# A cross-attention and ternary feed-forward kernel: new passes over the weights, an opening written out as lists of calls, fillers on PE

## Chip, cores and metric

One core of a Trainium2 chip. The metric is the device time of one execution in microseconds; before the change three runs took 662.36, 659.87 and 663.27 us, median 662.36.

## What is computed

The reference takes x (4 x 1024 x 512) and a context of the same shape. First an mLSTM-like attention with four heads of 128: queries are the layer-normed x, keys and values the context; gates come from small products of q, k and v, and the scores are weighted with decays from running sums and maxima of the gates. The heads are normalised, scaled by a weight and added to x. Then a feed-forward part with ternary weights and 8-bit activations:

```python
scale = 1.0 / jnp.clip(jnp.mean(jnp.abs(w)), 1e-05)
wq = jnp.clip(jnp.round(w * scale), -1.0, 1.0) / scale
...
gate = jax.nn.silu(_bitlinear(x, w_gate))
up = _bitlinear(x, w_up)
return _bitlinear(gate * up, w_down)
```

Each of the three weights has 512 x 2048 entries; the mean runs over a whole weight, so no entry can be rounded before all of that weight is read and summed. A bitlinear rounds its input rows to 127 steps of their largest entry. x plus attention plus feed-forward is the output.

## The kernel before

The sequence is cut into 8 groups g of 128 rows (NG), each with four batches b. The five engines' queues are written out by hand, one function per engine, and handshake over semaphores. A step `it` works on three groups at once: it prepares the coming group (statistics, transposes, scores: `x_stats`, `x_norm`, `transpose_xn`, `score`, `copy_qT`, `copy_scores`, then the gate rows of all four batches: `sum_gates`, `transpose_gates`, `forget_rows`, `exp_soft`, `log_soft`, `cumulate_rows`, `exp_rows`, `transpose_rows`, `copy_cols`), does the attention of the present one (`decay_argument`, `exp_decay`, `weigh`, `numerators`, `abs_sums`, `head_stats`, `head_scale`, `norm_heads`, `state_step`, `state_update`, `residual`) with its first gate-ups, and the rest of the feed-forward of the former one (`gate_up`, `silu`, `multiply`, `h_max`, `h_scale`, `round_h`, `transpose_h`, `down`, `result`). `exp_rows` writes the rows to memory and `spread_rows` reads them back broadcast to 128 partitions (`bc`). Steps -1, 0 and 1 are unrolled, steps 2 to 6 are a hardware loop, steps 7 to 9 are unrolled again; all run the same list `iteration`.

The weights are handled in the unrolled steps, in quarters of 128 x 2048: `weight_sum` (ACT, absolute sums, L837), `weight_total` (PE, L612) and `weight_scale` (DVE, L1244), `weight_divide` (ACT, times the factor plus a large constant that rounds, L847) and `weight_round` (DVE: subtract the constant and clip below, L1261, then clip above, L1264). The gate weight is staged in the space of the two other ternary weights, up and down in the feed-forward's working space FF, so w_down is loaded only when w_up is rounded. The first `gate_up` waits for eight rounded quarters and for all sums.

PE's transposes share one PSUM bank (TPB) and its attention products another (AT); each use waits for the evacuation of the one before, in an order that TP_ORDER and AT_ORDER number. An fp32 matmul shows as two records in the trace.

## Time and profile before

| | us |
|---|---|
| median of three runs | 662.36 |
| profiled execution | 657.75 |
| its span, first to last instruction | 655.9 |
| PE busy | 567.0 (86%) |
| DVE busy | 541.9 (83%) |
| ACT busy | 476.4 (73%) |
| POOL busy | 295.2 (45%) |

Times in the rows below count from the start of the span. PE is TensorE, ACT ScalarE, DVE VectorE, POOL GpSimd, SP the queue that issues most transfers. Busy times are sums over instructions that may overlap on PE; what an engine waited for stands in brackets behind a row.

### The profile page before, as it was taken

The numbers are of one execution on the slowest core, as the hardware profiler recorded it, in microseconds if no ns is written. First come the engines' busy times: TensorE is split into PE (matmuls) and PEld (weight loads), VectorE is DVE, ScalarE is ACT, GpSimd is POOL, SyncE is SP. The second block draws the span as 40 slices with busy tenths as digits, with TensorE's granted clock in tenths as the row PEclk, the third lists the DMA queues.
The fourth block names the chain that finished last, engine by engine and source line by source line (L and its number), as shares of the span: only waits on it lengthen the run. The fifth ranks groups of instructions, "written<-read, shape, count | busy, mean of one in ns | idle before, by whom it ended". The sixth has DMA issues, their size and how long they took to land. (4 is left out here: it accounts for less than half of the span.)

```text
span 655.9 us, 12646 instructions
## 1 busy us (share of the span) xinstructions
PE 567.0 (86%) x3566; PEld 365.2 (56%) x3566; DVE 541.9 (83%) x1442; ACT 476.4 (73%) x716; POOL 295.2 (45%) x475
## 2 busy tenths in 40 slices
PE   1825557799999999999999999999999998899995
PEld 0824444376566665576647656666557664455442
DVE  3149777998989898989899898989898889988763
ACT  1878776587858796788768785879678876855653
POOL 2012436544664546463564466454646346334200
PEclk9999999999999999999999999999999999999999
DMA  8944724101234102620252123410171041000001
GB/s 330 376 137 159 273 91 147 47 2 49 82 94 165 49 18 74 218 77 0 81 176 80 48 81 116 140 48 30 64 219 55 0 161 48 33 17 12 22 17 48
DMA packets 34208, 63.74 MB, mean 97 GB/s; under 512 B 2688, under 2 KB 19200, under 8 KB 31616
## 3 DMA queue, kind: packets, MB, share of 16 engines
q1 hardware_dynamic: 33600, 62.92, 28.0%
q10 hardware_dynamic: 576, 0.44, 0.3%
q8 instruction: 14, 0.23, 0.1%
q14 instruction: 18, 0.15, 0.1%
HBM read 54.84 MB, written 8.52 MB: 97 GB/s over the span
## 5 line engine op out<-in xcount | busy, mean ns | idle before, releaser
L573 PE MATMUL GU<-WQ,xqT 128*128 128x512 bf16 x1024 | 239.4, 381 | 6.6 <-DVE FF L1184 6.5
L573 PEld LDWEIGHTS GU<-WQ,xqT 128*128 128x128 bf16 x1024 | 97.2, 98 | 109.0 <-issue 6.5
L603 PE MATMUL ACC<-WQ,FF 128*128 128x512 bf16 x512 | 115.8, 379 | 2.9 <-ACT FF L829 2.9
L810 ACT ACTIVATE FF<-GU,cgu 128x512 f32<-128x512 f32 x128 | 86.7, 690 | 21.0 <-PE GU L573 19.3
L1184 DVE TENSOR_TENSOR FF<-FF,GU 128x512 f32<-128x512 f32 x128 | 85.1, 680 | 15.3 <-ACT FF L810 12.3
L603 PEld LDWEIGHTS ACC<-WQ,FF 128*128 128x128 bf16 x512 | 49.4, 98 | 59.3 <-ACT FF L829 3.7
L818 ACT ACTIVATE FF<-FF,magic,hs 128x1024 f32<-128x1024 f32 x64 | 79.2, 1242 | 3.1 <-DVE hs L1215 3.1
L776 ACT ACTIVATE work<-AT,pb 128x128 f32<-128x128 f32 x128 | 48.1, 455 | 15.8 <-POOL pb L1480 15.3
L520 PE MATMUL AT<-vext,CT 128*128 128x129 f32 x256 | 51.7, 295 | 4.7 <-ACT gate_parts L714 3.8
L1500 POOL TENSOR_TENSOR work<-work,norm_bc 128x512 f32<-128x512 f32 x32 | 41.8, 1306 | 23.8 <-ACT work L776 23.8
L1466 POOL TENSOR_SCALAR pb<-den 128x4 f32<-128x4 f32 x32 | 7.0, 218 | 98.7 <-DVE den L1122 98.7
L447 PE MATMUL TPB<-ident,xn 128*128 128x128 f32 x128 | 23.4, 313 | 28.4 <-DVE xn L996 12.5
L520 PEld LDWEIGHTS AT<-vext,CT 128*128 128x128 f32 x256 | 41.4, 204 | 9.0 <-issue 4.1
L1503 POOL TENSOR_TENSOR xin<-work,xin 128x512 f32 (+1 forms) x32 | 43.3, 1352 | 5.2 <-POOL work L1500 4.3
L588 PE MATMUL TPB<-ident,FF 128*128 128x128 bf16 x512 | 39.1, 219 | 7.3 <-DVE FF L1226 3.8
L522 PE MATMUL AT<-state,qw 128*128 128x129 f32 x224 | 43.3, 275 | 0.0
L1511 POOL TENSOR_SCALAR v<-mv 128x1 f32<-128x1 f32 x32 | 7.2, 226 | 79.4 <-DVE mv L1148 79.4
L588 PEld LDWEIGHTS TPB<-ident,FF 128*128 128x128 bf16 x512 | 32.6, 98 | 18.3 <-DVE FF L1226 4.7
L1423 POOL TENSOR_SCALAR va<-mv_a 128x1 f32<-128x1 f32 x32 | 6.3, 198 | 80.6 <-DVE mv_a L986 79.5
L537 PE MATMUL AT<-vext,ku 128*128 128x129 f32 x224 | 33.2, 293 | 9.1 <-ACT work L776 9.1
L1192 DVE TENSOR_REDUCE amax<-FF 128x1 f32<-128x1024 f32 x32 | 38.8, 1211 | 0.5 <-DVE state L1133 0.2
L1203 DVE TENSOR_REDUCE amax<-FF 128x1 f32<-128x1024 f32 x32 | 38.9, 1215 | 0.3
(117 smaller groups left out, 1201.4 us busy)
## 6 DMA issues: line engine op xcount, KB each, us to landing
bc<-gate_rows SPq DMA_DIRECT2D x32, 512.0 KB, 6.4
xin<-in_x SPq DMA_DIRECT2D x32, 256.0 KB, 2.8
kT<-in_ctx_t SPq DMA_DIRECT2D x8, 1024.0 KB, 4.8
vext<-in_ctx SPq DMA_DIRECT2D x32, 256.0 KB, 3.5
out<-FF SPq DMA_DIRECT2D x32, 256.0 KB, 2.3
WQ<-in_w_gate SPq DMA_DIRECT2D x4, 1024.0 KB, 13.0
FF<-in_w_up SPq DMA_DIRECT2D x4, 1024.0 KB, 15.5
FF<-in_w_down SPq DMA_DIRECT2D x4, 1024.0 KB, 4.7
```

Source lines behind the costliest of these rows:

```text
L520: last = nc.tensor.matmul(dst, CT[:, r, :], vext[:, b, k, :], start=True, stop=first(g))
L522: last = nc.tensor.matmul(dst, qw[:, r, :], state[:, r, :], start=False, stop=True)
L573: last = nc.tensor.matmul(dst, xqT[:, b, P * k:P * (k + 1)], w[:, k, 512 * j:512 * (j + 1)], start=(k == 0), stop=(k == KC - 1))
L588: last = nc.tensor.transpose(TP16[:, P * k:P * (k + 1)], transpose_low(h[:, b % 2, :], 8 * half + k), ident16[:, :])
L603: last = nc.tensor.matmul(ACC[:, :], hT[:, b % 2, P * k:P * (k + 1)], WD[:, k, :], start=(k == 0), stop=(k == JT - 1))
L776: last = nc.scalar.activation(work[:, b % 2, P * k:P * (k + 1)], AT[:, k // 2, VW * (k % 2):VW * (k % 2) + DH], ACT.Identity, bias=pb[:, 5 ...
L810: nc.scalar.activation(sg[:, j % 2, :], GU[:, 2 * (j % 2), :], ACT.Silu, scale=cgu[:, b, 0:1]).then_inc(silu_done, 1)
L818: nc.scalar.activation(h[:, b % 2, cut], h[:, b % 2, cut], ACT.Identity, bias=magic[:, 0:1], scale=hs[:, b % 2:b % 2 + 1]).then_inc(hq_rea ...
L1184: V.tensor_tensor(h[:, b % 2, 512 * j:512 * (j + 1)], sg[:, j % 2, :], GU[:, 2 * (j % 2) + 1, :], ALU.mult).then_inc(h_done, 1)
L1203: V.tensor_reduce(amax[:, 2:3], h[:, b % 2, 1024:2048], AX_X, ALU.max, apply_absolute_value=True).then_inc(dve_seq, 1)
L1500: G.tensor_tensor(work[:, b % 2, :], work[:, b % 2, :], norm_bc[:, :], ALU.mult).then_inc(pool_seq, 1)
L1503: G.tensor_tensor(xin[:, bass.ds(slot, 1), b, :], work[:, b % 2:b % 2 + 1, :], xin[:, bass.ds(slot, 1), b, :], ALU.add).then_inc(x1_ready, 1)
```

## The change

Steps -1, 0 and 1 are replaced by a function `opening` on each engine, a list of calls for groups 0, 1 and 2 up to the point where step 2 begins; OPENING_TP and OPENING_AT number the uses of the two banks in it. The decays and the loop, with its order, stay. On PE the list holds 131 fillers, products of the constant `ones` (fp32, 128 columns) into a PSUM bank that is not in use (`keep_warm`). The weights get new passes: a lift (times the factor plus the constant, on POOL or DVE), then either a sign of the lifted value minus the constant (ACT) or the former clip pair (DVE). w_gate is done by clips (two of its lifts on POOL, two on DVE), w_up and w_down by lifts on POOL and signs. The sums write their unused output to SBUF and no longer to PSUM. w_down's quarters are staged partly in the space of the gate weight's staging, and each load waits for one quarter. The wait for all three constants is split, and the zeroing of the state moves from DVE to POOL.

The core of the diff (in this order: staging, SP, PE, ACT, DVE, POOL):

```diff
+        def staged(m, c):
+            if m == 0:
+                return early[:, 2048 * c:2048 * (c + 1)]
+            if m == 2 and c < 2:
+                return early[:, 2048 * (2 + c):2048 * (3 + c)]
+            c = c if m == 1 else 3 if c == 2 else 1
+            return FF[:, 2048 * c:2048 * (c + 1)]
...
-            def load_quarter(m, src, c):
+            def load_quarter(m, c):
                 if m == 2:
-                    sp.wait_ge(w_ready, 4 + c + 1)
+                    sp.wait_ge(w_done[(2, 3, 7, 5)[c]], 1)
...
+                sp.dma_start(staged(m, c), (w_gate, w_up, w_down)[m][:, c, :]).then_inc(w_in[4 * m + c], 16)
...
+                load_x(0, 0)
+                load_x(0, 1)
+                load_k(0)
+                load_x(0, 2)
+                load_x(0, 3)
+                load_quarter(0, 0)
+                load_quarter(0, 1)
+                load_quarter(0, 2)
+                load_x(1, 0)
+                load_quarter(0, 3)
+                load_quarter(1, 1)
+                load_x(1, 1)
+                load_quarter(1, 0)
+                load_x(1, 2)
+                load_v(0, 0)
+                spread_rows(0, 0)
+                spread_rows(0, 1)
+                load_quarter(1, 2)
+                load_v(0, 1)
+                spread_rows(0, 2)
+                load_quarter(1, 3)
...
-                    pe.wait_ge(w_ready, 8)
-                    pe.wait_ge(wsum, 12)
+                    for i in range(8):
+                        pe.wait_ge(w_done[i], 1)
...
+            def keep_warm(n):
+                for _ in range(n):
+                    nc.tensor.matmul(GU[:, 3, 0:P], ones[:, :], ones[:, :], start=True, stop=True)
...
+                keep_warm(13)
+                transpose_xn(0, 0)
+                keep_warm(9)
+                score(0, 0)
+                transpose_xn(0, 1)
+                keep_warm(1)
+                transpose_xn(0, 2)
+                score(0, 1)
+                transpose_xn(0, 3)
+                keep_warm(2)
+                score(0, 2)
+                keep_warm(2)
+                score(0, 3)
+                keep_warm(4)
+                transpose_gates(0)
+                keep_warm(15)
+                weight_total(0)
+                keep_warm(3)
+                transpose_rows(0)
+                keep_warm(26)
+                numerators(0, 0)
+                keep_warm(18)
+                state_step(0, 0)
+                weight_total(1)
+                keep_warm(2)
+                numerators(0, 1)
+                transpose_xn(1, 0)
+                keep_warm(32)
+                state_step(0, 1)
+                transpose_xq(0, 0)
+                keep_warm(4)
+                numerators(0, 2)
+                gate_up(0, 0, 0)
+                gate_up(0, 0, 1)
+                state_step(0, 2)
+                transpose_xq(0, 1)
+                numerators(0, 3)
+                gate_up(0, 0, 2)
+                transpose_xn(1, 1)
+                weight_total(2)
+                transpose_xn(1, 2)
+                gate_up(0, 0, 3)
...
-            def weight_divide(m, c):
-                if c == 0:
-                    act.wait_ge(w_scaled, m + 1)
-                act.wait_ge(wsum, 4 * (m + 1))
-                cut = slice(2048 * c, 2048 * (c + 1))
-                nc.scalar.activation(stage[m][:, cut], stage[m][:, cut], ACT.Identity, bias=magic[:, 0:1],
-                                     scale=w_factor[:, m:m + 1]).then_inc(w_rounded, 1)
...
+                spare = xqT[:, :, :].rearrange("p b e -> p (b e)")
...
+                nc.scalar.activation(spare, staged(m, c), ACT.Abs,
+                                     accum_out=asum[:, m, c:c + 1]).then_inc(wsum[m], 1)
...
+            def weight_sign(m, c):
+                act.wait_ge(w_lifted[4 * m + c], 1)
...
+                nc.scalar.activation(ternary(m, c), staged(m, c), ACT.Sign,
+                                     bias=magic[:, 1:2]).then_inc(w_done[4 * m + c], 1)
...
+                copy_qT(0, 0)
+                copy_qT(0, 1)
+                copy_scores(0, 0)
+                copy_qT(0, 2)
+                weight_sum(0, 0)
+                copy_scores(0, 1)
+                copy_qT(0, 3)
+                weight_sum(0, 1)
+                copy_scores(0, 2)
+                weight_sum(0, 2)
+                copy_scores(0, 3)
+                exp_soft(0)
+                log_soft(0)
+                weight_sum(0, 3)
+                exp_rows(0)
+                weight_sum(1, 0)
+                exp_decay(0, 0)
+                weight_sum(1, 1)
+                exp_decay(0, 1)
+                abs_sums(0, 0)
+                weight_sum(1, 2)
+                norm_heads(0, 0)
+                weight_sum(1, 3)
+                copy_qT(1, 0)
+                abs_sums(0, 1)
+                weight_sign(1, 2)
+                weight_sum(2, 0)
+                weight_sign(1, 3)
+                norm_heads(0, 1)
+                round_x(0, 0)
+                exp_decay(0, 2)
+                weight_sum(2, 1)
+                weight_sign(1, 0)
+                abs_sums(0, 2)
+                weight_sign(1, 1)
+                copy_xqT(0, 0)
+                exp_decay(0, 3)
+                silu(0, 0, 0)
+                norm_heads(0, 2)
+                silu(0, 0, 1)
+                round_x(0, 1)
+                weight_sum(2, 2)
+                copy_xqT(0, 1)
+                abs_sums(0, 3)
+                weight_sum(2, 3)
...
+                round_h(0, 0, 0)
+                weight_sign(2, 0)
+                silu(0, 2, 0)
+                weight_sign(2, 2)
...
-            def weight_round(m, c):
-                cut = slice(2048 * c, 2048 * (c + 1))
-                dve.wait_ge(w_rounded, 4 * m + c + 1)
-                V.tensor_scalar(WQ[:, m, cut], stage[m][:, cut], MAGIC, -1.0, ALU.subtract, ALU.max).then_inc(dve_seq, 1)
-                s = count.next()
-                dve.wait_ge(dve_seq, s)
-                V.tensor_scalar(WQ[:, m, cut], WQ[:, m, cut], 1.0, None, ALU.min).then_inc(w_ready, 1)
...
+            def weight_lift(m, c):
+                V.tensor_scalar(staged(m, c), staged(m, c), w_factor[:, m:m + 1], MAGIC, ALU.mult, ALU.add).then_inc(w_lifted[4 * m + c], 1)
...
+                V.tensor_scalar(ternary(m, c), staged(m, c), MAGIC, -1.0, ALU.subtract, ALU.max).then_inc(dve_seq, 1)
...
+                V.tensor_scalar(ternary(m, c), ternary(m, c), 1.0, None, ALU.min).then_inc(w_done[4 * m + c], 1)
...
+                x_stats(0, 0, 0)
+                x_norm(0, 0, 0)
+                x_stats(0, 1, 0)
+                x_norm(0, 1, 0)
+                x_stats(0, 2, 0)
+                x_stats(0, 3, 0)
+                x_norm(0, 2, 0)
+                x_norm(0, 3, 0)
+                x_stats(1, 0, 1)
+                sum_gates(0)
+                forget_rows(0)
+                cumulate_rows(0)
+                weight_scale(0)
+                x_stats(1, 1, 1)
+                x_stats(1, 2, 1)
+                copy_cols(0)
+                weight_clip(0, 3)
+                keep_floor(0)
+                keep_decay(0, 0)
+                decay_argument(0, 0)
+                weigh(0, 0)
+                keep_decay(0, 1)
+                decay_argument(0, 1)
+                weight_lift(0, 1)
+                head_stats(0, 0)
+                weight_clip(0, 2)
+                keep_decay(0, 2)
+                x_norm(1, 0, 1)
+                weigh(0, 1)
+                weight_clip(0, 1)
+                state_update(0, 0)
+                weight_scale(1)
+                weight_lift(0, 0)
+                x1_stats(0, 0, 0)
+                head_stats(0, 1)
+                x1_scale(0, 0, 0)
+                x_stats(1, 3, 1)
+                weight_clip(0, 0)
+                decay_argument(0, 2)
+                weigh(0, 2)
+                state_update(0, 1)
+                keep_decay(0, 3)
+                x_stats(2, 0, 2)
+                head_stats(0, 2)
+                decay_argument(0, 3)
+                x1_stats(0, 1, 0)
+                x_norm(1, 1, 1)
+                x1_scale(0, 1, 0)
+                multiply(0, 0, 0)
...
+                forget_rows(1)
+                cumulate_rows(1)
+                multiply(0, 1, 1)
+                state_update(0, 3)
+                h_scale(0, 0)
+                multiply(0, 1, 2)
+                multiply(0, 1, 3)
...
-            dve.wait_ge(const_in, 16 * 3)
+            dve.wait_ge(gate_w_in, 16)
...
+                x_rstd(0, 0)
+                x_rstd(0, 1)
+                x_rstd(0, 2)
+                x_rstd(0, 3)
+                weight_lift(0, 2)
+                weight_lift(0, 3)
+                x_rstd(1, 0)
+                weigh_q(0, 0)
+                weigh_keys(0, 0)
+                fade_state(0, 1)
+                weigh_q(0, 1)
+                weigh_keys(0, 1)
+                head_scale(0, 0)
+                x_rstd(1, 1)
+                residual(0, 0, 0)
+                weigh_q(0, 2)
+                fade_state(0, 2)
+                weight_lift(1, 2)
+                x1_rstd(0, 0)
+                weigh_q(0, 3)
+                weight_lift(1, 3)
+                x_rstd(1, 2)
+                head_scale(0, 1)
+                weight_lift(1, 0)
+                weight_lift(1, 1)
+                residual(0, 1, 0)
+                head_scale(0, 2)
...
+            G.memset(state[:, :, :], 0.0)
```

## Rows read from the trace of the kernel before

**Rows 1.** Busy time by stage: start:end, length, then PE, PEld, DVE, ACT, POOL, granted clock, DMA.
```profile
12.45:48.99 36.54, 20.61 (x90) 18.62 (x90) 11.68 (x34) 28.34 (x38) 4.74 (x11) 1.00 0.72 274
48.99:105.30 56.31, 30.65 (x129) 27.17 (x130) 43.26 (x106) 44.43 (x54) 21.02 (x28) 1.00 0.45 159
105.30:131.00 25.70, 20.08 (x104) 10.23 (x103) 22.87 (x69) 14.33 (x26) 16.13 (x27) 1.00 0.34 113
131.00:202.00 71.00, 68.12 (x453) 43.83 (x453) 64.20 (x175) 54.65 (x87) 38.48 (x60) 1.00 0.22 72
```

**Rows 2.** Timeline of PE: start, duration, line, operation, records [idle before, releaser].
```profile
16.54 0.66 PE L463 MATMUL AT<-qT,kT 128*128 128x136 f32 x2
...
77.08 2.06 PE L537 MATMUL AT<-vext,ku 128*128 128x129 f32 x8 [3.94 <-ACT work L776]
...
105.30 5.29 PE L573 MATMUL GU<-WQ,xqT 128*128 128x512 bf16 x16
...
111.65 1.13 PE L537 MATMUL AT<-vext,ku 128*128 128x129 f32 x8 [0.78 <-ACT work L776]
...
202.04 0.66 PE L447 MATMUL TPB<-ident,xn 128*128 128x128 f32 x4 [0.69 <-ACT xqT L798]
```

**Rows 3.** Timeline of ACT, same columns.
```profile
36.49 0.19 ACT L714 ACTIVATE gate_parts<-AT 128x32 f32<-128x32 f32 x1
...
43.95 0.33 ACTq L746 DMA_DIRECT2D gate_rows<-bc_rows  x1
44.39 1.88 ACT L837 ACTIVATE GU<-FF 128x2048 f32<-128x2048 f32 x1 [0.47 <-ACT bc_rows L743]
...
48.40 6.06 ACT L847 ACTIVATE WQ<-WQ,magic,w_factor 128x2048 f32<-128x2048 f32 x3
...
56.82 0.62 ACT L753 ACTIVATE CT<-CT 128x512 f32<-128x512 f32 x1
...
105.55 0.17 ACT L763 ACTIVATE sum_abs<-AT 128x4 f32<-128x4 f32 x1 [0.55 <-PE AT L520]
...
110.00 1.51 ACT L776 ACTIVATE work<-AT,pb 128x128 f32<-128x128 f32 x4 [0.73 <-POOL pb L1480]
```

**Rows 4.** Timeline of DVE, same columns.
```profile
9.76 0.69 DVE L983 BATCH_NORM_STATS2 st_a<-xin 128x6 f32<-128x512 f32 x1 [0.78 <-DVE qT L1390]
...
50.51 1.23 DVE L1261 TENSOR_SCALAR WQ<-WQ 128x2048 bf16<-128x2048 f32 x1 [0.74 <-ACT WQ L847]
...
52.49 1.23 DVE L1261 TENSOR_SCALAR WQ<-WQ 128x2048 bf16<-128x2048 f32 x1
...
54.97 1.13 DVE L1091 SCALAR_TENSOR_TENSOR CT<-bc,cols,mask 128x128 f32<-128x128 f32 x4
...
60.30 0.69 DVE L1104 TENSOR_TENSOR CT<-CT,scores 128x512 f32<-128x512 f32 x1
...
64.18 2.06 DVE L1261 TENSOR_SCALAR WQ<-FF 128x2048 bf16<-128x2048 f32 x1
```

**Rows 5.** Landing of first x, first keys, first w_gate quarter, first rows broadcast.
```profile
DMA to landing us min/median/max: 3.1/3.2/3.3
...
DMA to landing us min/median/max: 7.6/7.6/7.6
...
DMA to landing us min/median/max: 10.0/10.0/10.0
...
DMA to landing us min/median/max: 4.4/4.4/4.4
```

**Rows 6.** Timeline of SP, issue of the first rows broadcast.
```profile
45.54 1.83 SPq L354 DMA_DIRECT2D bc<-gate_rows  x4
```

**Rows 7.** Timeline of POOL, same columns.
```profile
1.93 0.29 POOL L1565 CAST ident<-ident 128x128 bf16<-128x128 f32 x1
...
10.89 0.19 POOL L1423 TENSOR_SCALAR va<-mv_a 128x1 f32<-128x1 f32 x1 [8.67 <-DVE mv_a L986]
...
77.02 1.27 POOL L1500 TENSOR_TENSOR work<-work,norm_bc 128x512 f32<-128x512 f32 x1 [0.61 <-ACT work L776]
```

More of the change, by code:

```diff
@@ L402, in iteration @@
                 load_v(now, 2)
-                if step == -1:
-                    load_weights(0, w_gate)
                 load_v(now, 3)
@@ L682, in _ @@
+            pe.wait_ge(pool_const, 1)
+            opening()
             with pe.Fori(FULL, FULL_END) as it:
@@ L962, in _ @@
+            act.dma_start(CT[:, 0, 0:3 * KC * 8], gate_w).then_inc(gate_w_in, 16)
+            act.dma_start(bias_col[:, :], gate_b).then_inc(gate_b_in, 16)
+            act.dma_start(norm_bc[:, :], norm_w.rearrange("h d -> (h d)").partition_broadcast(P)).then_inc(norm_w_in, 16)
             act.wait_ge(dve_const, 1)
-            for it in range(-1, FULL):
-                iteration(it)
+            opening()
             with act.Fori(FULL, FULL_END) as it:
@@ L1399, in _ @@
                 dve.sem_inc(o_out[r], 16)
-            dve.wait_ge(pool_const, 1)
-            for it in range(-1, FULL):
-                iteration(it)
+            opening()
             with dve.Fori(FULL, FULL_END) as it:
@@ L1565, in _ @@
             G.tensor_copy(ident16[:, :], ident[:, :]).then_inc(pool_const, 1)
+            G.memset(state[:, :, :], 0.0)
+            G.memset(vext[:, :, :, DH:VW], 1.0).then_inc(state_zero, 1)
             count.n = 4
-            for it in range(-1, FULL):
-                iteration(it)
+            opening()
             with pool.Fori(FULL, FULL_END) as it:
```

452 lines of the change are left out of this document (324 added, 128 removed), and 10 rows, old and new, of tables (OPENING_AT, OPENING_TP).

## Prediction, made before the result was known

> **What bounds the kernel now.** I read the busy time by stage first, then the timeline of each engine up to the loop, then the landing times. From 131.00 to 202.00, an iteration like those of the loop, PE is busy 68.1 of 71.0 us, DVE 64.2, ACT 54.7: PE is the bound, and the diff leaves that order alone. The opening is another matter: PE is busy 20.6 of the 36.5 us to 48.99, 30.7 of the next 56.3, 20.1 of the next 25.7 [rows 1]. The step that the loop begins with (it = 2) starts on PE at 202.04 [rows 2]; all after that, 655.9 - 202.04 = 453.9 us, is not edited. So the whole question is how far the 202.04 moves.
>
> PE's first gate_up starts at 105.30; call it G. From G to 202.04 are 96.7 us, of which PE is busy 20.1 + 68.1 = 88.2 [rows 1, 2]: that stretch is nearly full, and G is late because two chains come late. ACT spends 6.06 us on end in dividing w_gate's quarters just when the first decays are due, and DVE is at its rounding passes: the broadcast of the first rows is issued at 45.54 and lands 4.4 us later, near 49.9, yet its decay argument starts only at 54.97, and the scores are weighted at 60.30 [rows 3 to 6]. Then each group of heads needs some 6 us from its row sums to its normalised heads (105.55 to 110.00 + 1.51) [rows 3].
>
> TensorE's granted clock reads 1.00 in every stage [rows 1], but a state step takes 2.06 us at 77.08 and 1.13 at 111.65 [rows 2]. So before G PE ran at the lower of its two levels (1.2 GHz), and the dense work from 105.30 on brought it to 2.4.
>
> **The change, part by part.**
>
> *Start.* DVE no longer waits for all three constants. Its first statistics start at 9.76 today [rows 4]; the first x lands 3.1 us after its issue at 0.8, and the small gate_w, issued at the same time, is taken to land with it, so 4.1 is possible: 5.7 us earlier. Today 6.8 us lie from there to the first score (16.54) [rows 2], 0.9 of them a transpose that now comes later: first score near 10. The keys land by 1.8 + 7.6 = 9.4, w_gate's first quarter by 3.2 + 10 = 13.2, no later than wanted [rows 5]. The zeroing of the state moves to POOL, which has nothing to do before 10.9 [rows 7].
>
> *Passes.* Today: 12 sums (1.88) and 12 divides (2.02) on ACT, about 47 us; 12 rounding pairs on DVE at 1.98 (50.51 to 52.49), 24 us [rows 3, 4]. After: the same sums, 8 signs on ACT in place of 12 divides; 2 lifts and 4 clip pairs on DVE; 10 lifts on POOL. A sign is not in the trace: between the sum's pass, 1.88, and the divide's 2.02; I take 2.0. A DVE lift I take as the first pass of a pair, 1.2 (at most the contended one, 2.06; a gain is excluded, since today DVE does no such pass). ACT: 47 to 39; DVE: 24 to 10 [rows 3, 4]. A POOL lift of 2048 elements is not in the trace either. A cast of 128 elements takes 0.29 and a single element 0.19, so 0.8 ns an element and 1.9 us; a two-operand product of 512 takes 1.27, so 5.1 [rows 7]. A lift has one tensor operand, as the cast: I take 1.9. POOL gains 19 us; it has the room, busy 21.0 of 56.3 [rows 1].
>
> *Staging and loads.* Load waits are now by quarter. On SP the third and fourth quarters of w_up and three loads of values stand behind spread_rows(0, 0), which waits for the rows. They are issued near 35 and, at the 10 us of a gate quarter, land by 45, when ACT wants them at 44 to 47: 0 to 2 us [rows 5].
>
> *Walk to G.* Sums of row durations along each queue, with 0.1 us for a hand-over. (1) Four scores: each costs ACT a copy to qT, a score copy and a sum, and PE half of what it cost; at the upper level 3.7 us each, copy of the last score ends at 24.8 (today 36.49 + 0.19). (2) Today 36.68 to the rows' write at 43.95 are 7.3; weight_sum(0, 3) now stands between the logarithm and the exponentials, +1.3: write at 33.4. (3) 1.6 to the broadcast's issue and 4.4 to landing: 39.4. Decay argument 1.13, exponential 0.62, product 0.69, with hand-overs 2.7: numerators(0, 0) at 42.1 [rows 3 to 6]. (4) Numerators 1.1, then the 6 us of the heads: norm_heads(0, 0) ends 49.5; weight_sum(1, 3) is behind it on ACT: 51.6. (5) Total and scale 1.5: w_up's factor at 53.1. (6) POOL in its order: lift(1, 2) to 55.1, x1_rstd, lift(1, 3) to 58.0, head_scale(0, 1) to 61.0, two lifts to 64.9. (7) ACT in its order behind them: sign, sum, sign to 61.3, norm_heads 62.7, round_x, exp_decay, sum to 66.1, two signs to 70.3, copy_xqT 70.8. G near 71; today 105.3.
>
> *Fillers.* 131 fp32 matmuls of 128 columns. A state step has eight records, a filler two, so at most 1.13 / 4 at the upper level (0.26 taken, since the step's time holds one tail) and 0.51 at the lower [rows 2]. At the upper level they lie in waits: keep_warm(26) runs from 33.8 to 40.6 (numerators due 42.1), keep_warm(18) 43.1 to 47.8 (state step due 49.6), keep_warm(32) 54 to 62.5 (due 62.7). Their cover is thin: at the lower level they end 5, 3 and 8 us after what they should precede.
>
> *From G to it = 2.* PE's 88.2 us of today, less 2 for the slow first gate-ups, plus what today was done ahead of G and now is behind it, the four scores of group 1, three transposes and the gates' transpose, about 10.5: 97 us. Not all of it is dense. ACT still has two sums, four signs (12 us) beside all its usual work, forget_rows and cumulate_rows stand in succession on DVE with two table loads on ACT between them, and multiply(0, 1, 1) behind; so by the same walk the first eight gate-ups need 40 us, with PE busy 29. What follows is the content of 131.00 to 202.00 and takes its 71.0, plus two signs, 2 x 2.0, near a full ACT: 75 at most, 74 taken [rows 1, 3]. it = 2 at 71 + 40 + 74 = 185; for hand-overs where POOL and DVE meet I add 2: 187, 15 us sooner than 202.04.
>
> That meeting is seen: the rounding pass that takes 1.23 at 52.49 takes 2.06 at 64.18 [rows 4]. By the Trainium skill, GPSIMD Engine Reference, Key points, POOL shares its SBUF interfaces with VectorE and contends with it in two-port modes or with two inputs; the pass at 64.18 agrees in kind, but no row shows ten long POOL passes.
>
> **The rivals.**
> *Clock.* The fillers, cut up by waits, don't lift PE, or it falls again in between. Price: in the four scores 1 to 2 us each, 6; before the first numerators and state step 5 + 3; behind keep_warm(32) 8, of which 5 lie beside the signs: 17, G near 88 and it = 2 near 204, all gain gone. It is slower from the point where the low level lasts beyond G: of the next 40 us PE's 29 become 58, +18: it = 2 at 222, 682 us in the units below. For it: PE was busy 51 of the 93 us before G today and stayed low [rows 1]; against: the dense stretch from 105.30 had lifted it by 111.65, and fillers are dense [rows 2]. By the Trainium skill, TensorE: Matmul & The Clock Gate, What's actually happening, the throttled state is the default and sustained activity releases it; the rise between 105.30 and 111.65 agrees.
> *POOL.* Lifts at 5.1: four of them ahead of G, +12.8, of which 3 are slack, and four later, +2: gain 3, so 659. For it: 64.18 and the two-operand price; against: one operand.
> *Better.* The walk after G is too cautious and PE is full: 71 + 97 + 3 = 171, gain 31, 631. For it: 96% of 131 to 202; against: three engines near full in one stretch.
>
> **How the numbers follow.** The profiled execution took 657.75 (span 655.9); with 15 less, 642.7. The median of the three runs, 662.36, is 4.6 above it, so the forecast for a median is 647. Forecast (637 to 656): 0.52. Better (625 to 637): 0.17. POOL (653 to 662): 0.15, half of it faster by over 0.5%. Clock, slower (666 to 682): 0.12; what lies between 659 and 666: 0.04. About 0.5% is what a measurement of this kernel can tell from no change: bounds 659.0 and 665.7. Faster 0.52 + 0.17 + 0.08 = 0.77, same 0.07 + 0.04 = 0.11, slower 0.12. Range: 630 leaves out 0.09 below, 668 about 0.1 above.
>
> **What would show it.** Right: the loop's steps 71 us apart as now; first score near 10; rows written near 33; G near 71; POOL lifts near 1.9; state step 1.1 us at 50. Wrong: a first score over 4 us apart from the next and state steps of 2 us (clock); lifts over 3 (POOL); signs each with a table load; G right but it = 2 over 120 us behind it, where the walk after G fails; loop steps other than 71.

## The result, and the profile after

The changed kernel takes 656.1 us (median of 15 runs, 652.1 to 662.0), the kernel before 660.95 us in 15 runs on the same chips (658.2 to 663.3): a ratio of 0.9917, 95% interval 0.9894 to 0.9939. It is faster, by 0.8%, just over what can be told from no change. The forecast was 647. The sign was right; of 15 us of gain 4.9 came.

The profiled execution after took 655.61 us (span 653.8, before 657.75 and 655.9). Busy time by stage, columns as in [rows 1]; the stages are: to the first numerators, to the first gate_up, to the transposed rows of group 1, to the step that the loop begins with (it=2).

```profile
7.48:40.44 32.96, 28.40 (x213) 26.93 (x211) 15.21 (x44) 21.09 (x32) 9.58 (x11) 0.90 0.82 315
40.44:75.77 35.33, 22.89 (x165) 22.41 (x165) 25.59 (x72) 23.18 (x31) 27.00 (x32) 0.80 0.66 242
75.77:112.87 37.10, 29.05 (x171) 19.04 (x174) 28.26 (x69) 29.01 (x49) 23.70 (x30) 0.91 0.16 57
112.87:196.96 84.09, 74.59 (x455) 47.78 (x462) 72.62 (x187) 60.92 (x91) 42.33 (x63) 0.94 0.29 95
```

No engine is full in any of the first three stages, and the granted clock is under 1.00 in all four. The timeline of PE after, the lines that answer to [rows 2] first:

```profile
10.17 0.50 PE L535 MATMUL AT<-qT,kT 128*128 128x136 f32 x2
...
50.59 2.06 PE L611 MATMUL AT<-vext,ku 128*128 128x129 f32 x8 [4.97 <-ACT work L953]
...
67.14 2.06 PE L611 MATMUL AT<-vext,ku 128*128 128x129 f32 x8 [4.25 <-ACT work L953]
...
75.77 4.80 PE L647 MATMUL GU<-WQ,xqT 128*128 128x512 bf16 x15 [3.22 <-ACT xqT L975]
...
112.57 0.36 PE L570 MATMUL TPB<-ident,col_rows 16*128 16x16 f32 x3 [3.24 <-ACT bc_rows L920]
112.87 5.22 PE L647 MATMUL GU<-WQ,xqT 128*128 128x512 bf16 x16
...
196.96 0.66 PE L517 MATMUL TPB<-ident,xn 128*128 128x128 f32 x4 [0.69 <-ACT xqT L975]
...
569.69 3.20 PE L647 MATMUL GU<-WQ,xqT 128*128 128x512 bf16 x8 [2.25 <-DVE FF L1457]
...
645.09 5.31 PE L678 MATMUL ACC<-WQ,FF 128*128 128x512 bf16 x16 [1.11 <-ACT FF L1006]
```

The first gate_up came 29.5 us sooner than before (75.77 against 105.30), it=2 only 5.1 sooner (196.96 against 202.04), and the end 2.1. Two state steps take 2.06 us behind waits of 4 to 5 us: PE is at its lower level (1.2 GHz) there, and again at the start of the gate-ups at 75.77 and 112.87 and at the two lines of the tail. The two lines of the tail in the kernel before:

```profile
574.77 1.89 PE L573 MATMUL GU<-WQ,xqT 128*128 128x512 bf16 x8 [2.25 <-DVE FF L1184]
...
648.96 3.63 PE L603 MATMUL ACC<-WQ,FF 128*128 128x512 bf16 x16 [1.12 <-ACT FF L829]
```

On ACT, the two signs and the copy ahead of the first gate_up, and the normalised heads that they stand behind:

```profile
31.21 0.33 ACTq L923 DMA_DIRECT2D gate_rows<-bc_rows  x1
...
65.50 1.50 ACT L953 ACTIVATE work<-AT,pb 128x128 f32<-128x128 f32 x4 [2.04 <-POOL pb L1840]
...
69.99 2.00 ACT L1030 ACTIVATE WQ<-FF,magic 128x2048 bf16<-128x2048 f32 x1
...
72.66 2.00 ACT L1030 ACTIVATE WQ<-FF,magic 128x2048 bf16<-128x2048 f32 x1
...
74.56 0.58 ACT L975 ACTIVATE xqT<-TPB 128x512 bf16<-128x512 int16 x1
```

The rows are written at 31.21 (43.95 in [rows 3]). norm_heads(0,1) waits 2.04 us for POOL. POOL from there back: the six operations of a head scale on 4 elements of each partition (four of the six shown for the first head scale, two for the second), and the lifts:

```profile
44.20 0.99 POOL L1826 TENSOR_SCALAR pb<-den 128x4 f32<-128x4 f32 x1 [0.22 <-DVE den L1393]
45.27 0.65 POOL L1828 TENSOR_SCALAR pb<-mv_b 128x4 f32<-128x4 f32 x1
...
46.52 1.64 POOL L1837 TENSOR_TENSOR pb<-pb,minus_half 128x4 f32<-128x4 f32 x1
48.24 0.67 POOL L1840 TENSOR_TENSOR pb<-pb 128x4 f32<-128x4 f32 x1
...
54.38 3.03 POOL L1881 TENSOR_SCALAR FF<-FF,w_factor 128x2048 f32<-128x2048 f32 x1 [1.24 <-DVEq L1530]
...
58.73 1.97 POOL L1881 TENSOR_SCALAR FF<-FF,w_factor 128x2048 f32<-128x2048 f32 x1
...
61.69 1.12 POOL L1826 TENSOR_SCALAR pb<-den 128x4 f32<-128x4 f32 x1
...
65.26 0.20 POOL L1840 TENSOR_TENSOR pb<-pb 128x4 f32<-128x4 f32 x1
65.44 3.92 POOL L1881 TENSOR_SCALAR FF<-FF,w_factor 128x2048 f32<-128x2048 f32 x2
```

And DVE beside the first of them:

```profile
43.92 1.21 DVE L1543 TENSOR_SCALAR WQ<-WQ 128x2048 bf16<-128x2048 f32 x1
45.17 0.69 DVE L1546 TENSOR_SCALAR WQ<-WQ 128x2048 bf16<-128x2048 bf16 x1
...
46.91 1.22 DVE L1543 TENSOR_SCALAR WQ<-WQ 128x2048 bf16<-128x2048 f32 x1
48.16 0.69 DVE L1546 TENSOR_SCALAR WQ<-WQ 128x2048 bf16<-128x2048 bf16 x1
```

Read the ends, not the starts. DVE's four passes end at 45.13, 45.86, 48.13 and 48.85; POOL's four slow operations end at 45.19, 45.92, 48.16 and 48.91, each 0.03 to 0.06 us behind. Beside these passes over 2048 columns an operation on four elements ends only when DVE's pass is over. Not every DVE operation does this: beside DVE's norm of 512 columns at 45.85 (0.54 us) POOL's operation at 45.88 took 0.20, the same as in e9 with no pass beside it. The profile of the run e4 below is of a disturbed execution; of it only differences within the opening are used.

### The profile page after: what moved, and what is told of

Its sections match the earlier page's. It is cut to its first block and busy times, and to the rows that moved or that the text cites. A ratio compares the mean times of both kernels' runs of the same rounds, so it can differ in the third digit from the quotient of the medians.

```text
span 653.8 us, 13097 instructions
## 1 busy us (share of the span) xinstructions
PE 588.2 (90%) x3768; PEld 387.9 (59%) x3828; DVE 539.2 (82%) x1427; ACT 467.8 (72%) x713; POOL 319.1 (49%) x487
## 5 line engine op out<-in xcount | busy, mean ns | idle before, releaser
L594 PE MATMUL AT<-vext,CT 128*128 128x129 f32 x256 | 50.3, 287 | 3.4 <-ACT gate_parts L891 2.1
L1802 POOL TENSOR_TENSOR qw<-qT,bc 128x512 f32<-128x512 f32 x28 | 37.3, 1336 | 18.0 <-DMA bc<-gate_rows 17.5
L685 PE MATMUL GU<-ones 128*128 128x128 f32 x262 | 38.2, 311 | 2.3 <-POOL ident L1996 2.3
```

The costliest lines, as they stand in the source:

```text
L594: last = nc.tensor.matmul(dst, CT[:, r, :], vext[:, b, k, :], start=True, stop=first(g))
```

## The experiments

All runs are of the changed kernel with one edit or a few. Times are medians; a ratio is to the kernel before, run beside it. Num is the first numerators(0,0) on PE, G the first gate_up, rows(1) the transposed rows of group 1, all in us of the profiled execution. Each stage is thus read from one execution; where the intervals of two ratios overlap, the times are not told apart. The run e5 was timed once.

| run | edit | time | ratio [95%] | num | G | rows(1) | it=2 |
|---|---|---|---|---|---|---|---|
| after | none | 656.1 | 0.992 [0.989, 0.994] | 40.44 | 75.77 | 112.57 | 196.96 |
| e1 | no fillers | 664.2 | 1.005 [1.001, 1.009] | 48.63 | 84.05 | 122.41 | 207.81 |
| e2 | more fillers | 652.2 | 0.988 [0.985, 0.991] | 42.31 | 76.40 | 112.08 | 195.02 |
| e3 | short lifts | 648.7 | 0.987 [0.981, 0.992] | 40.60 | 72.11 | 107.79 | 191.03 |
| e4 | short clips | 661.7 | 1.002 [0.998, 1.005] | 48.69 | 78.83 | 117.19 | 201.12 |
| e5 | short clips, fill on POOL | 658.7 | | 46.92 | 77.37 | 115.55 | 200.05 |
| e6 | short w_down passes | 657.4 | 0.997 [0.994, 1.000] | 40.71 | 75.65 | 112.46 | 197.14 |
| e7 | two clips on POOL | 669.2 | 1.013 [1.008, 1.018] | 40.46 | 76.99 | 118.58 | 209.58 |
| e8 | two lifts on DVE | 658.7 | 0.995 [0.991, 0.999] | 40.20 | 76.71 | 114.99 | 199.84 |
| e9 | head scale first | 655.8 | 0.991 [0.988, 0.994] | 40.35 | 72.89 | 112.92 | 197.64 |
| e10 | e9 and fillers | 652.5 | 0.984 [0.981, 0.987] | 42.13 | 74.62 | 112.22 | 194.38 |
| e11 | e10 and tail fillers | 650.6 | 0.981 [0.978, 0.984] | 42.51 | 75.04 | 112.65 | 194.02 |
| e12 | PE held at the start | 660.9 | 0.997 [0.995, 1.000] | 46.27 | 81.53 | 118.34 | 202.42 |
| e13 | e9, sum back | 652.5 | 0.989 [0.985, 0.993] | 40.72 | 72.90 | 110.02 | 192.35 |
| e14 | e13, fillers, tail | 647.3 | 0.980 [0.977, 0.983] | 40.66 | 73.01 | 109.21 | 191.56 |
| e15 | e9, short w_down passes | 655.1 | 0.992 [0.989, 0.995] | 40.74 | 73.06 | 111.98 | 193.92 |

**PE's level.** e1 takes the fillers away:

```
-                for _ in range(n):
+                for _ in range(0):
```

> The changed kernel with every filler matmul left out (157 of them, 314 records); the rest is the same. Clock theory (PE drops to its lower level in each wait of the opening, and what it does then at half speed lies on the path): without fillers PE stays low up to the first gate_up, the numerators and state steps of group 0 take 2.0 us each, the first gate_up comes at 79 instead of 75.8, the first fifteen gate-up records stay low for longer, it=2 begins at 201 to 205 instead of 197.0, and the time is 4 to 8 us longer than the changed kernel's. Rival (ACT and POOL set the pace of the opening, and PE's level costs nothing): the first gate_up stays within 1.5 us of 75.8, it=2 within 2 us of 197.0, and the time within 2 us of the changed kernel's.

(The changed kernel has 131 fillers, not the 157 counted there.) G came 8.3 us later and it=2 10.9 later; the kernel became slower than before. Two lines of PE in it, the first numerators, at the lower level, and the first gate-ups, which begin at it (sixteen records take 3.61 us in e2, below):

```profile
48.63 2.09 PE L594 MATMUL AT<-vext,CT 128*128 128x129 f32 x8 [8.71 <-DVE CT L1375]
...
84.05 5.75 PE L647 MATMUL GU<-WQ,xqT 128*128 128x512 bf16 x16 [2.93 <-ACT xqT L975]
```

The numerators were already 8.2 us late: most of the loss lies in the four scores, which follow one another on ACT 4.9 and 4.7 us apart (15.97, 20.86, 25.59, 30.32) instead of 3.3 and 2.9 (13.22, 16.52, 19.44, 22.39). So most of what the fillers are worth is won ahead of the numerators, where the first 22 stand before any score; those alone were not tried. The clock theory was right in kind, but had 3.2 us at G for what measured 8.3.

e2 lengthens and adds groups (excerpt):

```
-                keep_warm(18)
+                keep_warm(38)
                 state_step(0, 0)
...
-                keep_warm(26)
+                keep_warm(36)
...
+                keep_warm(12)
                 gate_up(0, 0, 0)
...
+                keep_warm(13, True)
                 transpose_rows(1)
```

With True a filler writes ACC, which nothing else uses between weight_total(2) and the first down.

> The changed kernel with fillers in every wait of PE of over 0.6 us between 24 and 127 us: the old groups lengthened (15 to 22, 3 to 7, 26 to 36, 18 to 38, 32 to 48), 12 new ones ahead of the first gate_up, and 37 behind it that write the down-projection's bank before its first use. Clock theory: the granted clock is 0.95 or more in each 10 us from 40 to 140, state steps take 1.1 instead of 2.06, the first gate_up comes at 73 to 74, the gate-ups from there at 3.5 us for fifteen records instead of 4.80, it=2 begins at 188 to 191 instead of 197.0, and the time is 6 to 9 us shorter than the changed kernel's. Rival (ACT sets the pace behind the first gate_up): the clock rises as above, but it=2 begins at 195 or later, and the time is within 2 us of the changed kernel's.

The granted clock is 1.00 in each 10 us from 50 to 150, and the state steps take 1.06 and 1.13:

```profile
53.42 1.06 PE L611 MATMUL AT<-vext,ku 128*128 128x129 f32 x8
...
76.40 3.61 PE L647 MATMUL GU<-WQ,xqT 128*128 128x512 bf16 x16 [0.17 <-issue]
...
195.02 0.66 PE L517 MATMUL TPB<-ident,xn 128*128 128x128 f32 x4 [0.69 <-ACT xqT L988]
```

Yet G was no sooner, and it=2 only 1.9. This kernel's rows came 1.8 us later (last section); from the numerators to G went 34.1 us instead of 35.3, so 1.2 were won there. The group of 38 ran into the state step at 53.42, which had waited for nothing else since 52.3; on the way to G this cost next to nothing, since w_up's total behind it on PE had ACT's last sum to wait for until 54.2. From G to it=2 went 118.6 us instead of 121.2: by this pair of executions the lower level costs 2.6 there. In the runs that leave everything behind G as it is, that stretch took from 118.9 (e3, granted clock 0.96) to 123.8 us (e1, 0.93), so single executions differ there by as much as the 2.6 without any added filler. Neither theory had the size.

**POOL ahead of G.** e3 cuts POOL's lifts of w_up, so that w_up isn't scaled:

```
                 pool.wait_ge(w_scaled, m + 1)
+                n = 16 if m == 1 else 2048
...
+                G.tensor_scalar(staged(m, c)[:, 0:n], staged(m, c)[:, 0:n], w_factor[:, m:m + 1], MAGIC, ALU.mult, ALU.add).then_inc(w_lifted[4 * m + c], 1)
```

> The changed kernel with POOL's four lifts of w_up cut from 2048 to 16 columns, so that most of w_up isn't scaled before its signs are taken. POOL theory (POOL's lifts and the head scales that queue among them set the first gate_up): head_scale(0,1) ends at 58 to 60 instead of 65.5, the last lift of w_up at 60 instead of 69.4, the first gate_up comes at 68 to 71 instead of 75.8, and it=2 begins 4 to 7 us sooner than 197.0, at 190 to 193. Rival (ACT's sums, signs and the norm chain set it): the first gate_up comes within 2 us of 75.8, and it=2 within 2 us of 197.0.

G at 72.11, 3.7 us sooner and a little outside its range (head_scale(0,1) ended at 62.9, not by 60: DVE's passes still held it), it=2 at 191.03, inside: POOL's lifts hold G. At it=2 even 5.9 us are won; the granted clock from G to it=2 was 0.96 here and 0.93 in the changed kernel, so not all of that need be POOL's.

e4 and e5 cut DVE's passes over w_gate, so that w_gate isn't rounded:

```
-                V.tensor_scalar(ternary(m, c), ternary(m, c), 1.0, None, ALU.min).then_inc(w_done[4 * m + c], 1)
+                V.tensor_scalar(ternary(m, c)[:, 0:16], ternary(m, c)[:, 0:16], 1.0, None, ALU.min).then_inc(w_done[4 * m + c], 1)
```

> The changed kernel with DVE's two lifts and four clips of w_gate cut from 2048 to 16 columns (the rest of the low-precision w_gate is set to 1.0 once at the start), so that DVE's wide passes at 36 to 64 us are gone and w_gate isn't rounded. Contention theory (POOL's small operations and its lift are slow because they run beside those passes): head_scale(0,0) takes 2.3 to 2.6 us instead of 4.7, lift(1,2) 2.0 instead of 3.03, and the first gate_up comes at 71 to 73 instead of 75.8. Rival (they are slow for another reason, or DVE's other passes do the same): head_scale(0,0) stays above 4 us and the first gate_up within 1.5 us of 75.8.

In e4 the fill of w_gate stood ahead of the first norm, and the first numerators came 8 us late, which spoils the forecast of G. head_scale(0,0) took 2.8 us, lift(1,2) 1.98, and from numerators to G went 30.1 us instead of 35.3. To repeat it without the late start, e5 put the fill on POOL:

> As the run with short clips (DVE's two lifts and four clips of w_gate cut to 16 columns, w_gate not rounded), but the fill of w_gate with 1.0 is on POOL while it has nothing else to do, not on DVE ahead of the first norm, which had pushed everything back by some 8 us there. Contention theory: the first numerators come at 40 to 41 as in the changed kernel, head_scale(0,0) takes 2.3 to 2.9 us instead of 4.7, lift(1,2) 2.0 instead of 3.03, and the first gate_up comes at 70 to 72 instead of 75.8. Rival (that run was quicker between numerators and gate_up only because everything had been late): the first gate_up stays within 1.5 us of 75.8.

Again the numerators came late, by 6.5 us, and the reason is the best view of the cause. DVE first, then POOL:

```profile
11.94 0.55 DVE L1265 TENSOR_SCALAR xn<-xin,mv_a,ra 128x512 f32<-128x512 f32 x1 [0.26 <-POOL ra L1786]
12.93 7.12 DVE L1265 TENSOR_SCALAR xn<-xin,mv_a,ra 128x512 f32<-128x512 f32 x1 [0.44 <-POOL ra L1786]
```

```profile
12.85 6.92 POOL L1928 MEMSET WQ<- 128x8192 bf16 x1
...
50.50 0.19 POOL L1826 TENSOR_SCALAR pb<-den 128x4 f32<-128x4 f32 x1 [0.22 <-DVE den L1393]
50.78 0.20 POOL L1828 TENSOR_SCALAR pb<-mv_b 128x4 f32<-128x4 f32 x1
...
53.11 0.20 POOL L1840 TENSOR_TENSOR pb<-pb 128x4 f32<-128x4 f32 x1
```

A norm of 0.55 us took 7.12: it began 0.08 us behind POOL's fill and ended 0.28 behind its end. The hold works both ways. And with DVE's wide passes gone, the head scale that took 4.7 us takes 2.8, and from numerators to G go 30.5 us. Both runs give 5 us of the stretch to DVE's passes. The rival, that it is shorter only because everything had been late, is met by e1 and e12: their numerators come 8.2 and 5.8 us late, and from there to G go 35.4 and 35.3 us, as in the changed kernel.

e8 moves two lifts of w_up to DVE:

```
                 decay_argument(0, 2)
+                weight_lift(1, 0)
+                weight_lift(1, 1)
...
                 head_scale(0, 1)
-                weight_lift(1, 0)
-                weight_lift(1, 1)
```

> The changed kernel with POOL's last two lifts of w_up (65.4 to 69.4 us, 3.92 together) put on DVE into its wait at 64.5 to 68.3, at 1.3 each. The computation is the same. POOL theory: the two signs of ACT that follow come 2 to 3 us sooner, residual(0,1) on POOL 3 to 4 us sooner, the first gate_up at 72.5 to 74 instead of 75.8, it=2 at 193 to 195, the time 2 to 4 us shorter. Rival (round_x and copy_xqT of the first batch, or the signs' place in ACT's order, set the first gate_up): within 1 us of 75.8.

G at 76.71, it=2 at 199.84: nothing won, the rival's case. The two lifts took 3.49 on DVE (66.38) instead of 2.6, the weighing behind them 1.76, and so the numerators that ACT's row sums wait for came later; the second sign, in order behind those sums, moved from 72.66 to 73.60. It was the wrong pair of lifts, if what counts is what stands ahead of head_scale(0,1); that is tested next.

e9 changes that order on POOL:

```
                 weigh_q(0, 3)
+                head_scale(0, 1)
                 weight_lift(1, 3)
                 x_rstd(1, 2)
-                head_scale(0, 1)
```

with norm_heads(0,1), round_x(0,0) and exp_decay(0,2) ahead of the second sign on ACT, the sum of w_down's second quarter behind G, and DVE's last clip behind the decay argument.

> The changed kernel with the second head scale put ahead of the second lift of w_up on POOL, norm_heads(0,1) with round_x(0,0) and exp_decay(0,2) ahead of the second sign of w_up on ACT (and one sum of w_down behind the first gate_up), and DVE's last clip of w_gate behind the decay argument. The computation is the same. POOL theory (what set the first gate_up is that head_scale(0,1) stood behind POOL's lifts): norm_heads(0,1) starts at 61.5 to 63 instead of 65.5, the first gate_up comes at 71.5 to 73.5 instead of 75.8, it=2 at 191.5 to 194.5, the time 2 to 4 us shorter than the changed kernel's. Rival (the lifts that now end later hold up the signs, and with them the first gate_up): the first gate_up within 1 us of 75.8.

The second head scale, first and last operation:

```profile
58.60 0.19 POOL L1826 TENSOR_SCALAR pb<-den 128x4 f32<-128x4 f32 x1
...
60.69 0.20 POOL L1840 TENSOR_TENSOR pb<-pb 128x4 f32<-128x4 f32 x1
```

It takes 2.3 us here, with no wide pass of DVE beside it and nothing late ahead of it (the numerators are at 40.35), and 3.8 in the changed kernel (61.69 to 65.46). G at 72.89, as expected; it=2 at 197.64, not at all. So G isn't the gate to it=2 by itself.

**Behind G.** That ACT's passes over w_down aren't the gate either had shown in e6, which cuts w_down's sums and signs on ACT to 16 columns, so that w_down isn't rounded and has a wrong factor:

```
-                nc.scalar.activation(ternary(m, c), staged(m, c), ACT.Sign,
+                nc.scalar.activation(ternary(m, c)[:, 0:n], staged(m, c)[:, 0:n], ACT.Sign,
```

> The changed kernel with ACT's four sums and four signs of w_down cut from 2048 to 16 columns, so that w_down isn't rounded and its factor is wrong. They are 4 times 1.9 and 4 times 2.0 us of ACT between 57 and 121 us. ACT theory (behind the first gate_up ACT is the engine that is never idle, and w_down's passes on it hold up the silus): it=2 begins 6 to 10 us sooner than 197.0, at 187 to 191. Clock theory (PE's lower level is what makes this stretch long): it=2 within 2 us of 197.0 unless the first gate_up itself moves, which should come within 2 us of 75.8 less what the two sums ahead of it give back, some 4.

Some 14 us of ACT's work are gone (four of 1.9 and four of 2.0, less eight of 0.2 to 0.3), and it=2 is at 197.14 (granted clock behind G 0.93, as in the changed kernel): the ACT theory fell. e7, which moves two of those signs to POOL as clips, shows how they can do harm instead:

```
-                weight_sign(2, 0)
-                weight_sign(2, 2)
...
                 weigh_keys(0, 3)
+                weight_clip(2, 0)
+                weight_clip(2, 2)
```

> The changed kernel with w_down's last two signs taken off ACT (116.5 and 119.0 us, 2.0 each) and made as two clips each on POOL, which has nothing to do from 104 to 118. The computation is the same. ACT theory: the silus and round_h behind them come 4 us sooner, it=2 begins at 193 to 195 instead of 197.0, the time is 2 to 4 us shorter than the changed kernel's. Rival (POOL's clips run beside DVE and slow it, or arrive later than ACT's signs did): it=2 at 196 or later, the time not shorter.

```profile
105.54 7.11 POOL L1886 TENSOR_SCALAR WQ<-WQ 128x2048 bf16<-128x2048 f32 x1
112.73 5.41 POOL L1889 TENSOR_SCALAR WQ<-WQ 128x2048 bf16<-128x2048 bf16 x1
...
130.82 2.48 POOL L1800 TENSOR_TENSOR qw<-qT,bc 128x512 f32<-128x512 f32 x2
```

The clip's first pass takes POOL 7.11 us, where a lift of as many elements takes 1.97. POOL was taken until 130.8, weigh_q(1,0) came 12.3 us later than in the changed kernel (118.55), and it=2 12.6 later.

Most of what took e9's gain was found at the norm of x for (1,2). DVE in e9:

```profile
83.48 0.89 DVE L1388 BATCH_NORM_STATS2 st_b<-AT 128x6 f32<-128x128 f32 x4 [1.32 <-ACT sum_abs L940]
...
85.57 0.53 DVE L1265 TENSOR_SCALAR xn<-xin,mv_a,ra 128x512 f32<-128x512 f32 x1
```

DVE waits for row sums that stand on ACT behind the sum of w_down that e9 had moved there. The norm is at 86.44 in the changed kernel: of 2.9 us 0.9 are left. Another 1.3 went to PE's level, which fell in one score of group 1: its last two parts take 1.52 and 1.71 us at 92.57, 0.95 and 0.94 in the changed kernel (93.43). e13 takes that sum back ahead of G, into ACT's wait for the third lift:

```
                 weight_sign(1, 3)
+                weight_sum(2, 1)
                 weight_sign(1, 0)
```

> The run with the head scale first, but w_down's second sum back ahead of the first gate_up, in ACT's wait for the third lift of w_up (66.1 to 67.8 there), so that only two sums stand between the first gate_up and abs_sums(0,3), as in the changed kernel. If the gain of 2.9 us at the first gate_up was lost again to that third sum: the first gate_up comes at 73 to 73.5, DVE's norm of x for (1,2) at 83.8 to 84.3 (85.6 with the third sum, 86.4 in the changed kernel), rows of group 1 are transposed at 110 to 111 instead of 112.9, it=2 at 193.5 to 195. Rival (something else behind the first gate_up, which doesn't move with it, sets the rows of group 1): rows at 112 or later and it=2 at 196 or later.

> The run with the head scale first, with ACT's sums and signs of w_down cut to 16 columns (w_down not rounded, its factor wrong). With the first gate_up where POOL put it, these passes did not show (it=2 at 197.1 against 197.0). If ACT's passes of w_down are what is late next once the first gate_up comes sooner: the first gate_up at 72.5 to 73, DVE's norm for (1,2) at 83.3 to 84, rows of group 1 at 109.5 to 110.5, it=2 at 192.5 to 194.5, against 197.6 with them. Rival: it=2 stays at 196 or later, and neither POOL's order nor ACT's passes set this stretch.

e13: norm at 84.35, rows(1) at 110.02, it=2 at 192.35, better than expected; part of that is PE's level, since the granted clock reads 1.00 from 120 to 140 us, in the changed kernel 0.82 and 0.84. e15, e9 without ACT's passes of w_down, has its norm at 84.52 and it=2 at 193.92, no sooner than e13 with all of them (its rows(1), at 111.98, missed; PE was lower there, 0.76 from 100 to 120). So, but for what PE's level adds in one execution or another, it is the place of one sum and not the load of the passes.

**Adding up.** e10 joins e9 with the longer fillers, e11 adds fillers to the last group, e14 does so with e13, its groups cut to that order's waits, and leaves the groups ahead of 31 us as they were.

```
+                warm_tail(it, 4)
                 down(former, 3)
```

> The order of the run with the head scale first, and the longer and added fillers of the run with more fillers (their groups cut to the shorter waits: 32 ahead of the first state step, 40 ahead of the second, 10 ahead of the first gate_up). If POOL's order and PE's level are separate losses, their gains add: the first gate_up at 72 to 74, 118.6 us from there to it=2, it=2 at 190.5 to 192.5, the time at 647 to 650. If PE's level only filled waits that POOL's order had made, the time is that of the better of the two alone, 652.

> As the run before it, with 16 more fillers ahead of two transposes and two down-projections of the last group. Clock theory for the tail: the last down takes 3.63 us in the profile instead of the 5.31 of the changed kernel, the granted clock is 1.00 in the last 40 us, and the time is 1 to 2 us shorter than without them. Rival: the last down is followed by what had waited anyway, or the fillers push it back: no gain.

> As the run with the sum back, with fillers cut to that order's waits (26, 36 and 32 ahead of numerators(0,0) and the two state steps, 8 and 18 ahead of the first gate_up, the 37 behind it, 16 in the last group), and the two groups ahead of 31 us (15 and 3) as in the changed kernel. In the three runs with 22 and 7 there, the rows' write landed 3.4 us after its issue and not 1.6. If the longer groups did that: the spread of the rows is issued at 32.8 to 33.0, numerators(0,0) come at 40.4, the first gate_up at 72.5 to 73.5, it=2 at 190.5 to 192.5, the time at 646 to 648.5. If they didn't: the spread at 34.6 again, all of it 1.8 us later, the time 648 to 650.5.

e10 did no better than e2 (652.5 and 652.2; ratios 0.984 and 0.988): its order had lost its gain as e9's had. e11 was 1.8 us below e10, as expected, though the runs of the two overlap (649.3 to 651.6 and 650.8 to 655.1). The last down of e10, then of e11:

```profile
643.50 5.31 PE L678 MATMUL ACC<-WQ,FF 128*128 128x512 bf16 x16 [1.12 <-ACT FF L1019]
```

```profile
642.53 3.40 PE L678 MATMUL ACC<-WQ,FF 128*128 128x512 bf16 x15 [0.40 <-ACT FF L1030]
```

e14 does all of it and gets about the sum: it=2 5.4 us sooner than in the changed kernel (e13 alone 4.6, e2 alone 1.9), 647.3 us, ratio 0.980, with the computation unchanged. It beats both kernels. PE in it:

```profile
50.78 1.13 PE L611 MATMUL AT<-vext,ku 128*128 128x129 f32 x8 [0.92 <-ACT work L977]
...
73.01 3.40 PE L647 MATMUL GU<-WQ,xqT 128*128 128x512 bf16 x15 [0.82 <-ACT xqT L999]
...
191.56 0.66 PE L517 MATMUL TPB<-ident,xn 128*128 128x128 f32 x4 [0.88 <-ACT xqT L999]
```

**The early start.** e12 holds PE until the three constants are in, as before:

```
             pe.wait_ge(pool_const, 1)
+            pe.wait_ge(dve_const, 1)
+            pe.wait_ge(gate_w_in, 16)
+            pe.wait_ge(gate_b_in, 16)
+            pe.wait_ge(norm_w_in, 16)
```

> The changed kernel with PE held at its start until the gate weights, the gate biases and the norm weights have landed and DVE's constants are made, as in the kernel before; all else as changed. If the early start is what it was counted at: the first score comes at 14 to 17 instead of 10.2, everything up to the first gate_up is 4 to 6 us later, the first gate_up at 80 to 82, it=2 at 201 to 203, the time 4 to 6 us longer than the changed kernel's. Rival (the walk to the first gate_up has slack behind the rows): under 2 us of it are left at the first gate_up.

First score at 16.07, G at 81.53, it=2 at 202.42: 5.9 us at the start, 5.8 at G, 5.5 at it=2. The walk has no slack, as it was counted.

## Why the prediction was right in sign and wrong in size

The time, 656.1, lies in the band of the rival POOL (653 to 662), but not by that rival's mechanism: no lift took 5.1 us. The forecast was made against the profiled execution: 657.75 - 15 = 642.7. It measured 655.6, 12.9 more. Of these 10.0 lie ahead of it=2 (196.96 against 187) and 3.0 in the tail (3.20 and 5.31 us for what took 1.89 and 3.63 before).

**Right.** First score at 10.17 (10). Rows written at 31.21 (33.4), sooner than foreseen. Signs 2.00, without a table load each; sums 1.90; DVE's lift 1.29 (1.2); POOL's lift 1.97 (1.9), so the rival POOL at 5.1 falls. Eight gate-ups some 40 us after G (40): the last of them is the first half of the line of sixteen records at 112.87, and ends near 116 by an estimate from the level there (granted clock 0.50 from 114 to 116). The loop's steps are 70.6 to 71.5 us apart, as before. The rival Clock did not happen as a whole, but its price was about right: without fillers (e1) the start of the scores' chain costs 8 us (6 foreseen) and the gain is gone.

**Steps 4 and 6 of the walk, head scales and lifts on POOL: mis-sized, 4.8 us at G.** The walk gave norm_heads(0,0) until 49.5, lift(1,2) until 55.1, head_scale(0,1) until 61.0, the lifts until 64.9. Measured: 50.4, 57.4, 65.5, 69.4; from there ACT's signs and the copy kept the distance, and G came at 75.77 instead of 71. The loss was larger than 4.8, and luck hid some of it: the numerators came 1.7 us sooner than in the walk (40.44 for 42.1). From their end the heads of step 4 took 8.9 us, not 6, with a head scale of 4.7 among them; in step 6 POOL took 11.1 us from w_up's factor to the end of head_scale(0,1), not 7.9. Alone, a lift has the price that the walk gave it, 1.97 (the first, beside DVE's lift at 54.37, took 3.03), and a head scale takes 2.3 (e9); what was missing is that POOL's operations stand still while DVE runs a wide pass. The prediction saw the meeting in [rows 4] (2.06 at 64.18), priced it at 2 us as a whole, and looked for it on DVE's passes, not on POOL's chain of tiny operations. The trace of the kernel before had that side too: the same small operation of POOL twice, then the second pass of DVE's rounding pair.

```profile
59.25 0.55 POOL L1426 TENSOR_TENSOR ra<-va,minus_half 128x1 f32<-128x1 f32 x1
...
62.53 1.77 POOL L1426 TENSOR_TENSOR ra<-va,minus_half 128x1 f32<-128x1 f32 x1
```

```profile
63.57 0.69 DVE L1264 TENSOR_SCALAR WQ<-WQ 128x2048 bf16<-128x2048 bf16 x1
```

The operation of 0.55 us takes 1.77 there and ends at 64.30, 0.04 us behind DVE's pass. e4 and e5 give back 5 us from numerators to G with DVE's passes short, e9 2.9 with the order alone.

The Trainium skill states this: SBUF — State Buffer, section "SBUF: two separate sides" says that the port pair that VectorE and GPSIMD share is an exclusive lock, held for the whole instruction, for a VectorE operation in a two-port mode or with two SBUF inputs, and that the loser blocks fully. The ends above (0.03 to 0.06 us apart) and the norm of 7.12 us agree in kind; which mode VectorE was in no run shows. The prediction had drawn on the Trainium skill's GPSIMD Engine Reference, Key points, which calls it contention; taken as a lock it would have put up to a whole pass on each of the small operations.

**PE's level behind G: not in the sum, 2.6 us.** The forecast took the state step at 50 as 1.1 us (it took 2.06 at 50.59) and PE as lifted once G had come, except for 2 us. The trace has it low again at 95.70, 112.87 and 126.96, each behind waits of 0.3 to 3.2 us. From G to it=2 went 121.2 us, over the 120 that the prediction had named as a sign that its walk fails there; at the upper level (e2, e14) 118.6. The share is that of single executions, and e14 differs in its orders too.

**From G to it=2 at the upper level: 118.6 for 116, 2.6 us.** Of this no run shows the place. What e9 and e13 show is that the stretch hangs on its orders, not on ACT's load, against the term "two signs near a full ACT": without all of them (e6) it=2 stayed where it was.

4.8 + 2.6 + 2.6 = 10.0. With the tail, 13.0 of 12.9. The first term and the last are read from the two traces; how the 5.2 between them divides is less sure.

**The tail was taken as not edited.** It isn't edited, but PE's level fell behind waits of 1.1 and 2.25 us there, while behind the same waits in the profile of the kernel before it did not. The times fit a level that changes from run to run, though only the profiled run shows where: of the 15 runs those with a mean granted clock of 0.976 to 0.978 took 652.1 to 652.2 us, those of 0.961 to 0.964 took 657.1 to 658.9. Fillers in the tail gave 1.8 us in the median (e11).

That e14 lands at 647.3, next to the 647 forecast, is luck: its G is at 73.01 and its it=2 at 191.56, where the walk had 71 and 187.

## What to carry to other kernels

Where VectorE and POOL both get new work, price the chain of small operations on one of them against the longest pass on the other, each hand-over at up to a whole pass, and put the small operations that others wait for ahead of wide ones in the queue. A gain at one point of an opening, here 2.9 us at the first gate_up, is worth only what the next engine in line lets through: follow it to the next in-order queue, where one pass of 2 us ahead of a row sum took most of it back. Ahead of a dense stretch fillers can be worth a good deal (8 us at the first gate_up here, most of it lost in the first latency-bound chain without them), but lengthen a group only with an eye on what it delays: the longer groups cost 1.8 us of rows in e2, e10 and e11.

## What the runs showed of the hardware that was not expected

On POOL the clip's two passes over 128x2048 took 7.11 us (bf16 from fp32) and 5.41 (bf16 from bf16) in e7, a lift in fp32 1.97. That POOL writes bf16 isn't enough to make it slow: the fill of 128x8192 in bf16 took 6.92 (e5), 1.7 for each 2048 columns. Clip and lift differ in type and in operations (subtract, max and min against times and plus); which of the two it is, no run shows.

The granted clock reads 1.00 where PE is plainly at its lower level if it hasn't been lifted yet: in e1 it is 1.00 in each 10 us up to 100, and eight numerator records take 2.09 us at 48.63, 1.16 in the changed kernel. It first falls below 1.00 in the changed kernel behind the rise that the fillers bring. Durations of known shapes tell the level, the column doesn't until then.

In the three runs with 22 and 7 fillers ahead of the rows' write instead of 15 and 3 (e2, e10, e11) the spread of the rows was issued at 34.59, 34.60 and 34.88 instead of 32.80, though ACT had issued the write at the same 31.2; e14, with 15 and 3 again, has 32.80. From write to spread is 1.6 us in all the other runs, with e1, which has no fillers, among them. So the longer groups do it. The three have 36 in place of 26 behind the rows as well, so which group it is was not separated, and how matmuls on PE delay a small write to memory stays open.
